# A fifth column width, 208, for the gate and up products of a 64-expert layer

**Profile.** One profiled execution on the slowest core, in us unless ns is written; L12 is line 12 of the kernel. 1 busy time (PEld: TensorE's weight loads), 2 busy tenths in 40 slices (PEclk: granted clock), 3 DMA queues, 4 the chain that ended last, 5 costly groups with the idle time before them and its releaser, 6 DMA issues. The chain is left out here.

```text
span 2944.4 us, 55280 instructions
## 1 busy us (share of the span) xinstructions
PE 2655.9 (90%) x15872; PEld 1807.3 (61%) x15873; DVE 1297.7 (44%) x4021; ACT 1071.8 (36%) x3262; POOL 1151.6 (39%) x1594
## 2 busy tenths in 40 slices
PE   7899979999999989997699998999999865999997
PEld 3464437777777757765576676766766552555554
DVE  5641112222222222221387878878878743333433
ACT  1120001111111111111387877877778810112221
POOL 1124702333333323323475766757757514111111
PEclk9989999999999999998799999999999955999999
DMA  6597627888878768775834615426335007354553
GB/s 244 206 415 311 255 77 215 225 234 240 231 210 236 227 178 238 225 213 138 224 83 95 148 41 137 121 64 141 93 68 139 2 2 293 99 153 144 164 163 79
DMA packets 204337, 498.25 MB, mean 169 GB/s; under 512 B 30537, under 2 KB 77769, under 8 KB 185729
## 3 DMA queue, kind: packets, MB, share of 16 engines
q1 hardware_dynamic: 164544, 399.76, 43.4%
q0 software_dynamic: 37312, 77.34, 11.3%
q10 hardware_dynamic: 2304, 19.01, 1.6%
HBM read 318.96 MB, written 180.45 MB: 170 GB/s over the span
## 5 line engine op out<-in xcount | busy, mean ns | idle before, releaser
L1248 POOL TENSOR_SCALAR q_prob<-q_prob,q_norm 128x256 f32<-128x256 f32 x1024 | 493.7, 501 | 308.0 <-DVE q_norm L1482 308.0
L816 POOL DMA_INDIRECT rows_added<-e_eo,e_back x98 | 152.4, 1555 | 700.9 <-DVE e_eo L918 359.0
L963 PE MATMUL e_pg<-e_xt,e_wgu 128*128 128x192 f32 (+3 forms) x1536 | 326.7, 356 | 31.5 <-DVE e_h L911 25.6
L370 PE MATMUL q_tps<-g_ident,q_prob 128*128 128x128 f32 x2048 | 278.9, 279 | 59.4 <-POOL q_prob L1248 58.2
L963 PEld LDWEIGHTS e_pg<-e_xt,e_wgu 128*128 128x128 f32 x1536 | 270.8, 193 | 79.1 <-issue 34.3
L370 PEld LDWEIGHTS q_tps<-g_ident,q_prob 128*128 128x128 f32 x2048 | 220.5, 141 | 126.1 <-POOL q_prob L1248 105.8
L1373 ACT ACTIVATE q_prob<-q_masked,q_ntop 128x256 f32<-128x256 f32 x512 | 256.3, 502 | 105.9 <-DVE q_ntop L1480 105.0
L1467 DVE CUSTOM_DVE_ANT_0 q_masked<-q_score,q_mask 128x256 f32<-128x256 f32 x512 | 196.1, 420 | 175.4 <-PE q_score L1620 140.9
L993 PE MATMUL e_po<-e_wd,e_h 128*128 128x512 f32 x588 | 265.4, 597 | 1.5 <-issue 1.5
L1373 ACT ACTIVATE q_prob<-q_score,q_ntop 128x256 f32<-128x256 f32 x512 | 232.7, 458 | 0.0
L2028 POOL DMA_INDIRECT out<-x_eo,x_token x45 | 69.5, 1545 | 385.6 <-DVE x_eo L2145 188.3
(11 more groups left out here) (263 smaller groups left out, 4543.5 us busy)
## 6 DMA issues: line engine op xcount, KB each, us to landing
e_wgu<-in_w_gate_up SPq DMA_DIRECT2D x64, 1408.0 KB
expert_slots<-z_zero SPq DMA_DIRECT2D x32, 1160.0 KB
e_xs<-expert_slots SPq DMA_DIRECT2D x254, 145.0 KB, 6.0
e_wd<-in_w_down SPq DMA_DIRECT2D x128, 256.0 KB
q_ks<-split SPq DMA_DIRECT2D x128, 256.0 KB, 5.7
x_wgu<-in_gate_up SPq DMA_DIRECT2D x15, 2048.0 KB, 8.4
split<-q_high SPq DMA_DIRECT2D x80, 256.0 KB, 2.9
expert_slots<-z_zero ACTq DMA_DIRECT2D x16, 1160.0 KB
```

What stands on the lines that cost most here:

```text
L370: mm = pe.transpose(psum[:, c * P:(c + 1) * P], src[:, c * P:(c + 1) * P], t.ident[:, :])
L816: pool.indirect_dma_start(out=d["y"], out_offset=bass.IndirectOffsetOnAxis(ap=back[p][:, s:s + 1], axis=0), in_=eo[p][:, s, :], in_offset= ...
L963: mm = pe.matmul(pg[q][:, 0:w], wgu[p][:, c, f:f + P], xt[p][:, c, 0:w], start=(c == 0), stop=(c == DC - 1))
L1248: pool.tensor_scalar(half, half, norm[(b * NU + u) % NN][:, k:k + 1], 1.0, ALU.mult, ALU.mult).then_inc(prob_ready, 1)
```

**Starting point.**

- time, median of 3 runs: 2935.26 us (2934.19 to 2941.17)
- the profiled execution's own time: 2946.14 us
- span of the profiled execution: 2944.4 us
- TensorE matmuls busy: 2655.9 us, 90%
- VectorE busy: 1297.7 us, 44%
- ScalarE busy: 1071.8 us, 36%
- GpSimd busy: 1151.6 us, 39%
- first and last start of the gate products of the 64 experts: 442.8 and 1372.1 us
- the 1536 gate matmuls of the 64 experts: 326.7 us, mean 356 ns

**Task.**

```python
x = x + tanh(g_xattn[0]) * attention0(layernorm(x), ctx, ctx)
x = x + tanh(g_ffn[0]) * mixture0(layernorm(x), ...)      # 64 experts, top 6, capacity 384
x = x + tanh(g_xattn[1]) * attention1(layernorm(x), mask, ctx, ...)
x = x + tanh(g_ffn[1]) * mixture1(layernorm(x), ...)      # 8 experts, top 2

# inside mixture0, per expert e, buf holds the rows sent to it
g  = einsum('ecd,efd->ecf', buf, w_gate)
u  = einsum('ecd,efd->ecf', buf, w_up)
eo = einsum('ecf,edf->ecd', silu(g) * u, w_down)
y  = y.at[token].add(eo * weight)                         # then a shared expert is added
```

**Patch.** The tuple of widths gets a fifth member, P + HALF + 16 = 208. The function by_width, which is built from this tuple, then nests one more comparison and one more body on TensorE, ScalarE and VectorE. Loads of 193 to 208 rows take the new body; loads of up to 192 pass one comparison more than before. The number of tiles of the other steps depends on by_load, which is not changed.

```diff
@@ -23,7 +23,7 @@
 SLOTS = E0 * CAP
 HALF, DH = P // 2, D // 2
-WIDTHS = (CAP, 2 * P, 2 * P - 32, P + HALF)
+WIDTHS = (CAP, 2 * P, 2 * P - 32, P + HALF + 16, P + HALF)
 WCOL = D
```

**Outcome.** The edit hardly moved the run time (+0.44%).

The change takes the kernel from 2936.31 us (7 runs, 2933.39 to 2942.06) to 2951.49 us (7 runs, 2945.70 to 2955.86). The ratio is 1.0044 with a 95% interval of 1.0028 to 1.0061, about 13 us (the two medians stand 15.2 us apart).

A forecast was written before the change was run, and what follows sets the result against it. The prediction took TensorE as the busy engine, with VectorE and GpSimd's loop at almost the same pace. It put the gain at 15 x 0.585 x 0.4 = 3.5 us, charged the comparison nothing, and forecast 2931.5 us, from 2925 to 2939.

The forecast's parts named there:

- The saving for one expert: Gate and up products on TensorE: sixteen columns fewer, 208 and not 224, were to save 0.585 us per expert.
- The number of experts: Stage of 64 experts: about 15 of the 26 at 224 columns were to fall in the new 208 class.
- The second loop: VectorE weighs, GpSimd adds, VectorE waits: paced at 14.40 us, so a run of 208 experts gains about 0.3 us each.
- Forty per cent of the saving: Stage of 64 experts: 40% of the 8.8 us saved on TensorE was to survive, 3.5 us.
- Charging nothing for the comparison: Extra comparison for loads up to 208 in three engines' queues: mostly under waits, charged at nothing.
- The way named for a slower result: Branch and jumped-over code on VectorE and GpSimd's loop: 0.25 us on some 50 experts, 2944 us; slower by over 0.3%, chance 0.11.

**Why the prediction was wrong.**

The main cause of the loss is the added comparison and body in VectorE's instruction stream, which delay VectorE at most experts, while TensorE already waits for VectorE at some. With the fifth comparison and body on all three engines and the widths unchanged the kernel took 2950.89 us against 2941.54 us (ratio 1.0036, 1.0021 to 1.0050), the same loss as with the whole change on that chip (2951.39 us, 1.0035), at the same mean granted clock as the kernel before (0.952). With them on VectorE alone it was 2944.59 us against 2934.78 us (1.0025, 1.0009 to 1.0041); on ScalarE alone there was no change (0.9999, 0.9985 to 1.0012). The mean granted clock with the code on VectorE alone was 0.952 against 0.953; at equal clock an estimated 3.9 us (2.2 to 5.7) of its 7.3 us remain, by a straight line through the executions on that chip. With the 1.9 to 2.8 us that TensorE's code adds at the end of the stage, read from traces, the 7.3 us come near the 10.6 us of all three engines.

- **The saving for one expert was right.** Sixteen columns less were to give 0.585 us; the trace has 0.59 us (8.68 us to 8.09 us). The number of experts was too low, 19 and not about 15, so 11.2 us and not 8.8 us left TensorE.
- **The second loop was rightly named, its pace was misread.** VectorE weighs, GpSimd adds the rows to memory, and VectorE waits for the adds. The prediction took two weight copies 14.40 us apart as the pace of this loop, so that a run of 208 experts, at 14.12 us on TensorE, would keep only 0.3 us of the saving each. But the copies of the same experts stand 14.12 us and 13.99 us apart in the kernel after, and TensorE passes three such experts in a row in 14.12 us each, against 14.70 us or 14.71 us before: there the whole 0.59 us is kept, and it is lost at other places.
- **How much survives depends on the code beside it.** Forty per cent of the saving was to survive. With 26 experts on 208 columns and no code added (the further columns that seven of them need were left out), 15.2 us of work went and the time fell by 0.08% (interval from 0.19% less to 0.04% more), about 2.3 us, or 15%. With the fifth width on TensorE alone, 11.2 us of work went and the time fell by 0.21% (0.08% to 0.33%), about 6 us or half, and 40% lies inside this interval. With the code on all three engines, 208 columns against 224 gained nothing (2951.39 us and 2950.89 us).
- **Where it is given back.** In the traces the 57 experts outside GpSimd's pauses did get shorter, from about 803 us to 797.6 us with the width on TensorE alone; the three experts that follow a pause of 5.5 to 7.6 us between two indirect DMAs got longer, from 61.3 to 66.7 us in the four kernels without 208 columns to 70.8 to 72.5 us in the four with them. The end of such a wait is set by GpSimd and the landing of its adds, and the lead of TensorE is lost there. With the lead, the next load of weights is issued before the last add and not after it, and VectorE is released 7.5 us after that add's issue rather than 4.7 us, at the first pause. In all eight traces the release came later the earlier this load was (3.4 to 4.8 us with the load behind the add, 7.0 to 8.8 us with it 0.5 us or more ahead); no run isolated the load as the cause. The longer wait is followed by more slow matmuls, about 1.2 us of them at the first pause.
- **Charging nothing for the comparison is the step that failed.** The prediction took the extra comparison in three engines' queues to hide "mostly under waits". On ScalarE it does. On VectorE it stands between weighing one expert and forming the hidden values of the next, and the adds and their landing follow from the weighing: for the same experts, the step from the weight copy to the weighing grew from 1.27 us to 1.39 us in one half of the loop and from 1.26 us to 1.44 us in the other, and that from weighing to the next silu product by up to 0.2 us. An estimate from these rows, 0.1 to 0.3 us for each of 64 experts, is 6 to 19 us if all of it counts; 7.3 us was measured with this code alone. The Trainium skill, "Advanced Engine Details and Errata", section Control Flow Timing, gives about 108 ns for a compare-and-branch; the steps of this trace grow by amounts of that order, 0.12 to 0.21 us, but some of them in places where no comparison was added.
- **TensorE's code had a price too, at the end of the stage.** There each engine's code is passed once, outside the loop. The last two experts took 31.2 to 31.4 us in the four kernels with four bodies on TensorE and 33.3 to 34.0 us in the four with five. No kernel had this code alone with the widths unchanged.
- **The way named for a slower result was in the main the one that happened**, an added branch and code on that loop for the narrow experts too. It was put at 2944 us, with a chance of 0.11; the time was 2951.49 us. The cost named, 0.25 us on 50 experts or 12.5 us, is near the 13 us measured, but the 3.5 us of gain set against it did not show, and part of the cost lies at instructions that have no branch between them.

With the narrower products the parts do not simply add up. Adding the code on VectorE and ScalarE, with the narrower work there, to the kernel that has the fifth width on TensorE alone takes the ratio from 0.9979 to 1.0035, some 16 us; on VectorE alone it cost 7.3 us. Both have intervals of several us. It may be that VectorE's loop counts for more of the experts once TensorE's products are shorter: before its gate products TensorE waited for VectorE's hidden values for 25.6 us in the trace before and 33.2 us in the trace after. No run separated this. It also stays open how much of VectorE's loss is the comparison itself and how much is where its code now lies, and what makes GpSimd pause.

**What to carry to other kernels.**

A specialised body for a class of the data is not free for the classes that do not use it: count which engines need the branch, and leave it out of the one on whose loop the adds and releases hang. When another loop makes the busy engine wait at some places, a lead gained elsewhere can be lost there: taking 0.6 us from TensorE for each of 19 experts gave about 6 us where it showed most, and adding 0.1 to 0.3 us to VectorE's steps cost about 7 us. The gap between two events of a loop is its pace only if the loop waits for nothing outside it: the 14.40 us shrank with TensorE's work. Before such a change, look at each engine's steps between its last wait and the instruction that releases the next engine.

**What was not expected of the hardware.**

Code added on VectorE delays instructions that it does not touch: the copy of the weights (L884) and the taking of the addresses (L886) stand next to each other in one body, and the second started 0.07 or 0.08 us after the first at every expert before, and 0.17 to 0.20 us after it at 13 of 64 with the code added, the same 13 each time. It did so in each of the four kernels with the longer code on VectorE and in none of the other four. No instruction packet was moved between 530 and 1340 us in the traces before and after, nor with the code on VectorE alone, so the loop was not loaded again; where the delay comes from is open.

GpSimd's pauses between two indirect DMAs fall on the same issues, the 83rd, the 129th and the 164th, whatever the width and in all eight traces, and last 5.5 to 7.6 us where the usual gap is 0.3 us.
